# A graph layer in a loop over two batches, with early statistics, a softplus in parts and one kind of load issued by ScalarE

**Profiler page.** How to read it: one execution, slowest core, us unless ns; L and a number is a source line. 1 busy time by engine, 2 the same in 40 slices (tenths; PEclk the granted TensorE clock), 3 DMA queues, 4 the chain that set the end, 5 groups by cost and what they waited for, 6 DMA issues and landing times.

```text
span 3191.6 us, 57541 instructions
## 1 busy us (share of the span) xinstructions
PE 3069.1 (96%) x12743; PEld 1757.1 (55%) x12743; DVE 2956.9 (93%) x4816; ACT 2945.2 (92%) x2179; POOL 2507.2 (79%) x1284
## 2 busy tenths in 40 slices
PE   8999999999999999999999999999999999999998
PEld 4555555555555555555555555555555555555554
DVE  6999999999999999999999999999999999999998
ACT  7998999999989999999999999999999999999997
POOL 5877878778787877877878778778787787877876
PEclk9999999999999999999999999999999999999999
DMA  9999999999999988879788788787787978878885
GB/s 254 248 258 255 268 256 262 262 257 262 259 256 262 269 257 270 262 248 288 247 261 267 251 269 261 248 283 251 246 270 249 284 247 258 272 251 262 271 254 159
DMA packets 192668, 822.88 MB, mean 258 GB/s; under 512 B 28688, under 2 KB 61456, under 8 KB 127120
## 3 DMA queue, kind: packets, MB, share of 16 engines
q1 hardware_dynamic: 192656, 822.76, 88.7%
HBM read 814.25 MB, written 8.39 MB: 258 GB/s over the span
## 4 chain that ended last, share of the span: by engine, by line
POOL 41%; issue 30%; DMA 17%; SPq 4%; POOLq 4%; PE 2%; DVE 1%; ACT 0%; DVEq 0%; ACTq 0%
POOL factor L284 39%; DMA sq_wide<-squares 12%; DMA squares<-adj_sq 5%; SPq L198 3%; POOLq L273 3%; PE filt_ps L578 2%; POOL x_bd L261 1%; PE z_ps L573 1%; SPq L188 1%; POOLq L283 1%; POOL rft L275 1%; POOL adj_sq L269 1%; DVE product L392 1%; DMA dist_wide<-distances 0%; POOLq L261 0%
## 5 line engine op out<-in xcount | busy, mean ns | idle before, releaser
L284 POOL TENSOR_TENSOR factor<-sq_wide,rft 128x1024 f32<-128x1024 f32 x1024 | 2398.0, 2370 | 211.3 <-DMA sq_wide<-squares 104.6
L578 PE MATMUL filt_ps<-h,weights_sb 64*128 64x512 f32 x8192 | 2547.3, 607 | 11.6 <-DVE product L392 2.4
L392 DVE SCALAR_TENSOR_TENSOR product<-filt_ps,b_col,factor 128x512 f32<-128x512 f32 x2048 | 1511.7, 741 | 197.0 <-POOL factor L284 112.4
L578 PEld LDWEIGHTS filt_ps<-h,weights_sb 64*128 64x128 f32 x8192 | 1230.9, 186 | 801.4 <-issue 464.3
L573 PE MATMUL z_ps<-gauss,weights_sb 64*128 64x512 f32 x4096 | 1411.7, 612 | 90.7 <-ACT soft L505 86.3
L400 DVE TENSOR_REDUCE y_now<-product 128x4 f32<-128x512 f32 x2048 | 1376.5, 675 | 0.0
L505 ACT ACTIVATE soft<-z_ps,weights_sb 128x2048 f32<-128x2048 f32 x512 | 1003.2, 1959 | 88.5 <-PE z_ps L573 79.8
L514 ACT ACTIVATE h<-soft 128x2048 f32<-128x2048 f32 x512 | 973.6, 1902 | 0.2
L573 PEld LDWEIGHTS z_ps<-gauss,weights_sb 64*128 64x128 f32 x4096 | 559.8, 187 | 512.4 <-issue 347.7
L494 ACT ACTIVATE sq<-dist_wide,weights_sb 128x1024 f32<-128x1024 f32 x512 | 584.6, 1142 | 13.4 <-DMA dist_wide<-distances 6.7
L499 ACT ACTIVATE gauss<-sq 128x1024 f32<-128x1024 f32 x512 | 536.1, 1047 | 0.1
(11 more groups left out here) (41 smaller groups left out, 282.4 us busy)
## 6 DMA issues: line engine op xcount, KB each, us to landing
sq_wide<-squares SPq DMA_DIRECT2D x512, 1024.0 KB, 10.1
dist_wide<-distances SPq DMA_DIRECT2D x1024, 256.0 KB, 7.8
squares<-adj_sq SPq DMA_DIRECT2D x512, 8.0 KB
x_sb<-x_t SPq DMA_DIRECT2D x64, 64.0 KB, 7.1
adj_sb<-distances SPq DMA_DIRECT2D x64, 64.0 KB, 7.6
out_t<-out_sb SPq DMA_DIRECT2D x64, 64.0 KB, 9.0
weights_sb<-weights SPq DMA_DIRECT2D x1, 545.5 KB, 5.4
```

The source lines that it names most:

```text
L284: nc.gpsimd.tensor_tensor(factor[:, n % R_RING, :, :].rearrange("p u (c j) -> p u c j", c=GROUPS), sq_wide[:, p % RING, :, n % 2, :].rearr ...
L392: nc.vector.scalar_tensor_tensor(out=product[:, c, :], in0=filt_ps[:, c, :], scalar=b2_col[:, 0:1], in1=factor[:, n % R_RING, c % 2, :], o ...
L578: return nc.tensor.matmul(filt_ps[:, c, :], w2_sb[rows, :], h[rows, buf, c, :], start=first, stop=not first)
```

**Old kernel.**

| what | us |
|---|---|
| median time | 3176.15 |
| profiled execution's own time | 3193.43 |
| span of its trace | 3191.6 |
| PE, DVE, ACT, POOL busy | 3069.1, 2956.9, 2945.2, 2507.2 |
| DVE `hd` (L348), 65 of them | 102.8 |
| DVE `xn` (L327), 64 of them | 82.2 |
| DVE `soft_d` (L344), 65 of them | 72.1 |
| DMA: moved, mean rate, share of 16 engines | 822.88 MB, 258 GB/s, 88.7% |

**Task.**

```python
g = jnp.exp(coeff * (e[:, :, :, None] - offsets) ** 2)          # 64 offsets from 0 to 5
h = ssp(jnp.einsum('bijg,fg->bijf', g, W1) + b1)                # ssp(x) = softplus(x) - ln 2
Wf = jnp.einsum('bijf,gf->bijg', h, W2) + b2
rf = jnp.einsum('bjd,fd->bjf', r, Wa)                           # r = max(layernorm(x), 0)
y = jnp.einsum('bjf,bijf->bif', rf, (Wf * Am) * Am)             # Am = adj, A = e = adj
y = ssp(jnp.einsum('bif,df->bid', y, Wd1) + bd1)
return x + jnp.einsum('bid,ed->bie', y, Wd2) + bd2
```

**Change tried.** Every engine's loop covers two batches, so that buffers are chosen by a constant parity. The statistics of batch b+2 are taken by DVE in the seventh pair of batch b, in three places; POOL centres and scales `x`, early in the next batch, in place of DVE's `xn`. `rft` and `yt` are double buffered and their copies are gone; `x_bd2` has two buffers in place of four. The node layer's softplus becomes `ln(0.5 + 0.5 exp(min(z, 40))) + max(z - 40, 0)`: DVE writes both parts of z from PSUM, ACT's Ln writes `hd` itself, and PE multiplies both parts by Wd2 and adds them up in PSUM. DVE's `cut_hidden` and `softplus_hidden` are gone. The loads of the replicated distances (two for each pair) are issued by ACT, behind Ln of the pair, and no more by SP.

```diff
@@ SP
-            def batch(b, following, last):
+            def batch(b, odd, following, last):
                 for p in range(PAIRS):
                     g = b * PAIRS + p
-                    ahead = p + 6
-                    if not last or ahead < PAIRS:
-                        sp.wait_ge(sq_done, g + 3)
-                        load_dist(b + ahead // PAIRS, ahead % PAIRS)
                     if p == 2 and not last:
                         store_squares(b + 1)
...
-                    if p == SLOT_FIRST + 1 and following is not None:
-                        sp.wait_ge(xn_done, b + 1)
+                    if p == 0 and following is not None:
+                        sp.wait_ge(centred, b + 1)
                         sp.wait_ge(adj_squared, b + 1)
-                        sp.wait_ge(rstd_done, b + 1)
-                        load(following, b % 2)
+                        load(following, odd)
@@ POOL
-            def norm_help(b):
-                nc.gpsimd.tensor_tensor(x_bd2[:, b % 4, :], x_sb[:, b % 2, :], bd2_all[:, :], ALU.add)
+            def centre(b, odd):
                 pool.wait_ge(var_ready, b + 1)
                 nc.gpsimd.tensor_tensor(rstd[:, :], var_eps[:, :], power_col[:, :], ALU.pow).then_inc(rstd_done, 1)
+                nc.gpsimd.tensor_tensor(xc[:, :], x_sb[:, odd, :], mean_var[:, 0:1].broadcast_to([P, F]),
+                                        ALU.subtract).then_inc(centred, 1)
+            def normalise(b):
+                pool.wait_ge(rstd_done, b + 1)
+                pool.wait_ge(centred, b + 1)
+                nc.gpsimd.tensor_tensor(xn[:, :], xc[:, :], rstd[:, 0:1].broadcast_to([P, F]),
+                                        ALU.mult).then_inc(xn_done, 1)
-            def take_rft(b):
-                pool.drain()
-                pool.wait_ge(slot_done, slots_before(b))
-                nc.gpsimd.tensor_tensor(rft[:, :], rft_next[:, :], zeros[:, :], ALU.add).then_inc(rft_set, 1)
-                pool.wait_ge(rft_set, b + 1)
...
-            def batch(b, last):
-                take_rft(b)
+            def batch(b, odd, last):
+                pool.wait_ge(slot_done, slots_before(b))
                 for n in range(TILES):
-                    factors(b, n)
+                    factors(b, odd, n)
+                    if n == TILE_X_BD2:
+                        add_bd2(b, odd)
...
-                    if n == 2 * STEP_STATS + 1:
-                        pool.wait_ge(batch_in, LOADS * (b + 2))
-                        norm_help(b + 1)
-                    if n == 2 * STEP_SQUARE_A + 1:
-                        square_adj(b + 1, STORES * (b + 1))
+                    if n == TILE_SQUARES:
+                        pool.wait_ge(batch_in[1 - odd], loads_to(b + 1, 1 - odd))
+                        square_adj(b + 1, 1 - odd, STORES * (b + 1))
+                    if n == TILE_RSTD:
+                        centre(b + 1, 1 - odd)
+                    if n == TILE_NORM:
+                        normalise(b + 1)
@@ DVE
-            def normalise(b):
-                dve.wait_ge(rstd_done, b + 1)
-                nc.vector.tensor_scalar(xn[:, :], x_sb[:, b % 2, :], mean_var[:, 0:1], rstd[:, 0:1],
-                                        ALU.subtract, ALU.mult).then_inc(xn_done, 1)
-            def cut_hidden(turn):
-                dve.wait_ge(soft_d_exp, turn)
-                nc.vector.tensor_scalar(soft_d[:, :], soft_d[:, :], EXP_CEILING, None, ALU.min).then_inc(soft_d_cut, 1)
-            def softplus_hidden(turn):
-                dve.wait_ge(soft_d_ln, turn)
-                nc.vector.scalar_tensor_tensor(out=hd[:, :], in0=zd[:, :], scalar=-LN2, in1=soft_d[:, :],
-                                               op0=ALU.add, op1=ALU.max).then_inc(hd_done, 1)
             def take_hidden(src):
-                nc.vector.tensor_scalar(zd[:, :], src, bd1_col[:, 0:1], None, ALU.add).then_inc(slot_done, 1)
+                nc.vector.tensor_scalar(zd_over[:, :], src, bd1_over[:, 0:1], 0.0, ALU.add, ALU.max)
+                nc.vector.tensor_scalar(zd_low[:, :], src, bd1_col[:, 0:1], HIDDEN_CEILING, ALU.add,
+                                        ALU.min).then_inc(slot_done, 1)
...
-            def take_y(b):
-                dve.wait_ge(summed, CHUNKS * PAIRS * b)
-                nc.vector.tensor_copy(yt[:, :], y_now[:, :]).then_inc(y_ready, 1)
...
             def batch(b, odd, ahead, last, safe_z):
                 for p in range(PAIRS):
+                    norm_now = p == STEP_STATS and ahead
                     chunk(b, p, 0)
...
+                    if norm_now:
+                        dve.wait_ge(batch_in[odd], loads_to(b + 2, odd))
+                        norm_stats(b + 2, odd)
                     chunk(b, p, 1)
                     add_up(b, odd, p, 0)
+                    if norm_now:
+                        norm_mean(b + 2)
                     chunk(b, p, 2)
                     add_up(b, odd, p, 1)
+                    if norm_now:
+                        norm_var(b + 2)
@@ ACT
+            def load_dist(b, p):
+                t = 2 * (p % 2)
+                for u in range(2):
+                    act.dma_start(dist_wide[u * M:(u + 1) * M, p % RING, :, :],
+                                  distances[b, p // 2, u, t:t + 2, :].partition_broadcast(M)).then_inc(dist_in[p % RING], 16)
             def ln_hidden(turn):
-                act.wait_ge(soft_d_cut, turn)
-                nc.scalar.activation(soft_d[:, :], soft_d[:, :], ACT.Ln, bias=0.5,
-                                     scale=0.5).then_inc(soft_d_ln, 1)
+                act.wait_ge(soft_d_exp, turn)
+                nc.scalar.activation(hd[:, :], soft_d[:, :], ACT.Ln, bias=0.5, scale=0.5).then_inc(hd_done, 1)
...
                     ln_z(g, p % 2, safe_z)
+                    ahead = p + 6
+                    if not last or ahead < PAIRS:
+                        act.wait_ge(sq_done, g + 3)
+                        load_dist(b + ahead // PAIRS, ahead % PAIRS)
                     if more:
                         gaussians(b + over, (p + 2) % PAIRS)
@@ PE
-                nc.tensor.matmul(slot_b, hd[:, :], wd2_sb[:, :], start=True, stop=True).then_inc(slot_ready, 1)
+                nc.tensor.matmul(slot_b, zd_over[:, :], wd2_sb[:, :], start=True, stop=False)
+                nc.tensor.matmul(slot_b, hd[:, :], wd2_sb[:, :], start=False, stop=True).then_inc(slot_ready, 1)
```

More of the change, by code:

```diff
@@ L24 @@
 EXP_CEILING = 2.0 ** 60
+HIDDEN_CEILING = 40.0
 SAFE_Z = 40.0
@@ L29 @@
 SLOT_FIRST, SLOT_SECOND = 2, 5
-STEP_STATS, STEP_NORM, STEP_SQUARE_A = 0, 1, 1
-STEP_EXP, STEP_CEILING, STEP_LN, STEP_SOFTPLUS = 3, 3, 4, 4
+STEP_STATS, STEP_EXP, STEP_LN = 6, 3, 4
+TILE_X_BD2, TILE_SQUARES, TILE_RSTD, TILE_NORM = 0, 1, 2, 3
 SLOTS = 4
@@ L91, in gnn_kernel @@
         xnt = sb("xnt", [P, N])
[L92 to L98, removed]
+        xc = sb("xc", [P, F])
+        rft = sb("rft", [P, 2, N])
+        x_bd2 = sb("x_bd2", [P, 2, F])
+        yt = sb("yt", [P, 2, N])
+        bd1_over = sb("bd1_over", [P, 1])
+        zd_low = sb("zd_low", [P, N])
+        zd_over = sb("zd_over", [P, N])
         soft_d = sb("soft_d", [P, N])
@@ L121, in gnn_kernel @@
         weights_in = sem("weights_in")
-        batch_in = sem("batch_in")
+        batch_in = [sem("batch_in_even"), sem("batch_in_odd")]
         cleared = sem("cleared")
@@ L146, in gnn_kernel @@
         summed = sem("summed")
-        y_ready = sem("y_ready")
-        rft_set = sem("rft_set")
+        x_bd2_done = sem("x_bd2_done")
         slot_ready = sem("slot_ready")
         slot_done = sem("slot_done")
+        stats_done = sem("stats_done")
         mean_done = sem("mean_done")
+        centred = sem("centred")
+        aggregating = sem("aggregating")
         var_ready = sem("var_ready")
@@ L166, in gnn_kernel, with loads_to @@
         STORES = 16 * 2 * QUARTERS
+        def loads_to(b, odd):
+            return LOADS // 2 * (b - odd) + LOADS
         def slots_before(b):
@@ L236, in _ @@
                 load_squares(0, p)
-            sp.wait_ge(batch_in, LOADS)
+            sp.wait_ge(batch_in[0], LOADS)
             load(1, 1)
-            for p in range(RING, RING + 2):
-                sp.wait_ge(sq_done, p - RING + 1)
-                load_dist(0, p)
             def store(b, count):
@@ L245, in store @@
                 sp.dma_start(out_t[:, b, :], out_sb[:, :]).then_inc(out_written, 16)
[L247 to L251, removed]
+            batch(0, 0, 2, False)
+            batch(1, 1, 3, False)
+            store(0, slots_before(2))
+            with sp.Fori(2, B - 3, 2) as even:
+                for odd in range(2):
+                    batch(even + odd, odd, even + odd + 2, False)
+                    store(even + odd - 1, slots_before(even + odd + 1))
+            batch(B - 2, 0, None, False)
             store(B - 3, slots_before(B - 1))
-            batch(B - 1, None, True)
+            batch(B - 1, 1, None, True)
```

(192 more changed lines are left out.)

11 lines of the change are left out of this document (4 added, 7 removed).

**Forecast.** The prediction took ACT's row of work and waits as the bound: 49.3 us a batch less 1.8 and 0.1 is 47.4, times 64 is 3034, plus 20 to 30, about 3065 us, range 2995 to 3150.

**Outcome.** The kernel now needs 1.3% less time.

The changed kernel took 3140.2 us (median of 4 runs, 3135.6 to 3144.8) against 3178.5 us of the kernel before on the same chip: a ratio of 0.9871, 95% interval 0.9838 to 0.9904. It is faster by 1.3%, where 3065 us was forecast. Where some runs of a kernel were disturbed and took some per cent longer, its ratio is from the others.

A forecast was written before the change was run, and what follows sets the result against it.

The forecast's parts named there:

- The forecast's sum: Whole kernel: 49.3 - 1.8 - 0.1 is 47.4 us a batch, times 64 is 3034, plus 20 to 30: about 3065 us.
- start and end: Outside the 64 batches: some 20 us in the kernel before, 20 to 30 us added for the changed kernel.
- ACT sets the pace: In an undisturbed pair ACT works back to back, 5.64 us between squares, 45.1 us for 8 pairs; its waits come on top.
- Removed waits: Each batch: ACT's 1.8 us wait for DVE's cut goes; POOL's variance wait, 7 us, costs only a few tenths through late `factor`.
- the 1.2 us that ACT waits for PE: ACT's wait each batch for PE's first layer, mostly where the corner of PSUM is lent out; the lent corner stays.
- Transfers: POOL's waits for replicated squares stay; at 47.4 us a batch DMA must average 271 GB/s, near its present fullest stretches.
- ACT's issues: A pair's two distance-load issues, 1.28 us on SP, go on behind ACT's Ln of 1.90 us while it computes.
- The forecast's way to a slower kernel: ACT's activations wait for its issues: a tenth costs 66 us, all 655 us, giving about 3720 us; chance of slower 0.13.

**Why the gain came out at a third of the forecast.**

**The main cause.** DVE's loop over two batches, 351 instructions long, stops DVE for 5.1 us (153.5 us over 31 times, of which one of 1.2 us comes before the loop) at each of its 30 jumps back, while instructions are fetched again: in each stop a packet of the instruction queue moves, and DVE goes on some 2 us after its start. With DVE's loop by one batch (211 instructions) and everything else of the change kept, the kernel took 3000.0 us in place of 3140.2: 140 us, 4.7 us for each jump. With DVE's loop of the kernel before written for two batches a turn and nothing else changed, that kernel went from 3184.4 to 3368.7 us. With four batches a turn (700 instructions) the changed kernel took 3072.5 us, with 14 stops for 14 jumps. With one batch a turn and the body filled up to 347 instructions with waits that were long met, it took 3363.3 us. The instruction queue moved 0.07 MB before and 1.34 MB after, and 0.10 MB where the loop was short. The Trainium skill's page "Runtime: NRT & Kernel Launch", section "Instruction fetch mechanics", says that a taken branch whose target isn't in the window of two pages makes the engine wait for a transfer, while straight code is fetched ahead; the four-batch loop, which runs through 700 instructions without a stop and stops once a turn, agrees. With 128 instructions put before the loop of 182 the kernel before took 1.0005 of its time, so a short loop is free at two places; whether the place matters for a long one wasn't tried.

**The step that failed.** The forecast's sum took from each batch what the change removes and put the new form of the loops at nothing, without a reason: no term stood for a DVE loop body of twice the length. That term is 140 us, measured by taking DVE's loop back to one batch. Two more terms were mis-sized. A batch without the stops takes 46.0 us and not 47.4, which is 90 us less in 64 batches, and start and end take 56 us and not 30: 3065 - 90 + 26 + 140 = 3141. That the measured 3140 us lies inside the stated range of 2995 to 3150 us is luck, since the missing cost and the underrated gain partly cancel.

**ACT sets the pace: right, as far as the traces tell.** The forecast took the undisturbed pair of 5.64 us, 45.1 us a batch, and added ACT's small activations and waits. With DVE's loop by one batch eight squares of ACT lie 46.00 us apart. Pairs still take 5.64 us, two of the eight 0.2 us more for a small activation each, and one 0.5 us more, of which ACT waits 0.37 for PE at the second lent corner: 45.1 + 0.4 + 0.5 = 46.0. In the seven other pairs ACT has no idle time. PE has none either between 600 and 2600 us in that kernel's profile, where the ends of its matmuls are modelled:

```profile
600.00:2600.00 2000.00, 2000.00 (x8741) 1203.66 (x8738) 1835.88 (x3130) 1983.97 (x1480) 1717.79 (x912) 1.00 0.96 279
```

(The columns are the stretch and its width, busy us and instructions of PE, its weight loads, DVE, ACT and POOL, the granted clock, the DMA share and GB/s.) So PE has hardly more room than ACT; that ACT is the limit is read from its row without gaps, and no run changed one of the two alone.

**Removed waits: right in kind, too small in size.** The forecast took off 1.9 us a batch, of which 1.8 for ACT's wait for DVE's cut (the minimum that DVE took before ACT's Ln in the node layer), and left the 1.2 us that ACT waits for PE. In the traces the batch went from 49.1 us (median from square to square; the forecast's 49.3 came from too low a start and end) to 46.0 without the stops, 3.1 us less. ACT's wait for PE between 600 and 2600 us fell from 48.0 to 16.0 us, from 1.2 to 0.4 us a batch, and its wait for the node layer's z, 9.0 us in that stretch before, is gone. With the cut's 1.8 us these make 2.8 of the 3.1. So ACT's wait for PE, which was put down mostly to the corner of PSUM that PE lends to the node layer, falls by two thirds although both corners are still lent. Why it fell is argued from the rows and not separated by a run: over the span DVE lost 247 us of work, `xn` of 1.3 us in the very pair of the first corner among it, and POOL its wait for the variance, 280.9 us in that stretch, behind which `factor` came late.

**Transfers: the waits stay, but they are no limit yet.** The forecast expected POOL's waits for the replicated squares to stay and 271 GB/s to be near the most. Without the stops the kernel moves 279 GB/s between 600 and 2600 us, at a DMA share of 0.96, so the transfer engines have little room left. Its waits in that stretch have POOL's wait for the squares as before (it was 49.6 us), and behind it next to nothing:

```profile
POOL factor L289 <- DMA sq_wide<-squares: 50.7, 28, 4.2
...
ACT soft L517 <- PE z_ps L590: 16.0, 43, 0.4
DVE product L387 <- POOL factor L289: 1.3, 3, 0.7
```

DVE waits 1.3 us for `factor`, where it waited 65.8 us in the kernel before, and ACT doesn't wait for a distance in this stretch. Putting the loads of the distances back on SP in this kernel cost about 30 us, a ratio to the kernel before of 0.9516 (two times) against 0.9426.

**ACT's issues: right.** The two issues, 1.13 us together, run inside Ln's 1.91 us, and the pair stays at 5.64 us from square to square. This is seen in the changed kernel's timeline, with ACTq the part of ACT that issues; from Ln's start to the next Gaussian are 1.80 us, as in the kernel before, where SP issued:

```profile
1054.12 1.15 ACT L506 ACTIVATE sq<-dist_wide,weights_sb 128x1024 f32<-128x1024 f32 x1
...
1059.76 1.15 ACT L506 ACTIVATE sq<-dist_wide,weights_sb 128x1024 f32<-128x1024 f32 x1
1060.80 1.91 ACT L526 ACTIVATE h<-soft 128x2048 f32<-128x2048 f32 x1
1061.06 1.13 ACTq L499 DMA_DIRECT2D dist_wide<-distances  x2
1062.60 1.05 ACT L511 ACTIVATE gauss<-sq 128x1024 f32<-128x1024 f32 x1
```

The forecast's way to a slower kernel, ACT waiting for its own issues (up to 655 us), didn't come about; the cost came from DVE, which the forecast took to be relieved.

**Start and end: too small.** They were put at 20 to 30 us. DVE's first product starts at 40.6 us in place of 25.0 us, behind a wait of 23.1 us for the second batch's load, whose statistics DVE now takes before its loop. Without the stops 3000 - 64 x 46.0 leaves 56 us, where 3178.5 - 64 x 49.1 leaves 36 in the kernel before.

**What to carry to other kernels.**

Unrolling a loop by two for constant buffer indices wasn't free here: count the instructions of each engine's body in the built program, waits and register operations included, before and after. In these profiles an overlong body shows as an idle time of 4 to 8 us "for issue" at every jump back and as an instruction queue that moves over a megabyte; shortening that one engine's loop took the whole cost away, making its turns fewer and longer half of it, and the other engines' loops could stay as they were. And an engine with slack on average may still be what makes the pacing engine wait: follow a wait back through both.

**What the runs showed of the hardware that was not expected.**

- DVE's loops of 182 and 211 instructions ran without a stop, and those of 347, 351, 360 and 700 stopped at each jump back, for 4 to 8 us. What lies between wasn't tried, nor a long loop at another place. The Trainium skill's page "Advanced Engine Details and Errata", section "ISA Cache", gives 32 KB and two lines of 256 instructions; by that alone 351 instructions might be thought to fit, and the runs show that at its place they don't. The instruction queue's packets came one at a time, 8192 bytes each, five in a turn of 351.
- PE's loop over two batches has 348 instructions in the built program, with each matrix product counted once, and some 950 records a turn in the trace, which has the passes of a product one by one. It shows no such stop: PE's next instruction starts within 0.03 us of each of its 30 branches, and all but 5 of the 93.5 us that PE stood idle before its filter's matmuls are put down to DVE. The same section gives TensorE four times the room, which agrees.
- A stop of DVE costs PE's clock too: the granted clock had a mean of 0.72 in the 6 us after the one shown, and over the changed kernel's span its filter matmuls took 620 ns on average, where they took 606 without the stops.
